# A two-layer graph network: the norms' last pass on ScalarE instead of VectorE, and new instruction queues

**Trace summary.** One profiled execution on the slowest core, in us unless ns is written; L12 is line 12 of the kernel. 1 busy time (PEld: TensorE's weight loads), 2 busy tenths in 40 slices (PEclk: granted clock), 3 DMA queues, 4 the chain that ended last, 5 costly groups with the idle time before them and its releaser, 6 DMA issues.

```text
span 3297.4 us, 77945 instructions
## 1 busy us (share of the span) xinstructions
PE 3113.3 (94%) x27108; PEld 2756.9 (84%) x27108; DVE 2724.4 (83%) x5234; ACT 2203.4 (67%) x5706; POOL 1883.6 (57%) x1481
## 2 busy tenths in 40 slices
PE   4899999999999999999999999999999999999997
PEld 3788888888888888888888888888888888888886
DVE  5588888888888888888888888888888888888873
ACT  2577667667667667667667667667667667667663
POOL 1356566566566566566556556556556556556554
PEclk9899999999999999999999999999999999999998
DMA  4000000000000000000000000000000000000000
GB/s 129 26 24 29 25 25 29 25 25 29 25 25 29 25 25 29 25 25 29 25 25 29 25 25 29 25 25 29 25 25 29 25 26 29 24 27 29 23 14 14
DMA packets 98857, 93.52 MB, mean 28 GB/s; under 512 B 9856, under 2 KB 98048, under 8 KB 98816
## 3 DMA queue, kind: packets, MB, share of 16 engines
q1 hardware_dynamic: 98816, 92.97, 9.5%
HBM read 76.17 MB, written 16.78 MB: 28 GB/s over the span
## 4 chain that ended last, share of the span: by engine, by line
issue 43%; POOL 27%; DVE 19%; PE 7%; ACT 1%; DVEq 1%; POOLq 1%; SPq 1%; DMA 0%; ACTq 0%
POOL hid_lo L956 10%; DVE norm L762 5%; POOL res L951 5%; POOL res L948 5%; DVE masked L819 5%; POOL norm L951 3%; POOL norm L948 2%; POOL rstd L939 2%; DVE s_least L810 2%; DVE stats L751 2%; DVE masked L775 1%; DVE norm L747 1%; DVE hT_lo L767 1%; POOL rec_wide L966 1%; PE ps_f L248 1%
## 5 line engine op out<-in xcount | busy, mean ns | idle before, releaser
L956 POOL TENSOR_TENSOR hid_lo<-hid_full,hid_hi 128x512 fp32r<-128x512 f32 x512 | 837.6, 1655 | 367.4 <-ACT hid_hi L600 366.2
L939 POOL TENSOR_TENSOR rstd<-vareps,neg_half 128x2 f32<-128x2 f32 x256 | 202.7, 792 | 809.4 <-DVE vareps L757 796.4
L248 PE MATMUL ps_f<-down_w_hi,hid_hi 128*128 128x256 f32 x2048 | 594.5, 290 | 0.6 <-POOL hid_lo L956 0.4
L250 PE MATMUL ps_f<-down_w_hi,hid_lo 128*128 128x256 f32 x2048 | 570.0, 278 | 0.0
L249 PE MATMUL ps_f<-down_w_lo,hid_hi 128*128 128x256 f32 x2048 | 569.5, 278 | 0.0
L615 ACT ACTIVATE prob<-ps,s_least 128x256 f32<-128x256 f32 x1024 | 469.5, 479 | 19.4 <-DVE s_least L810 18.5
L762 DVE TENSOR_SCALAR norm<-norm,meanvar,rstd 128x256 f32<-128x256 f32 x512 | 383.6, 790 | 116.8 <-POOL rstd L939 116.4
L819 DVE SCALAR_TENSOR_TENSOR masked<-adj_in,prob 128x1024 f32<-128x1024 int32 x256 | 422.5, 1670 | 20.1 <-ACT prob L623 20.0
L248 PEld LDWEIGHTS ps_f<-down_w_hi,hid_hi 128*128 128x128 f32 x2048 | 384.8, 188 | 32.1 <-issue 25.0
L249 PEld LDWEIGHTS ps_f<-down_w_lo,hid_hi 128*128 128x128 f32 x2048 | 386.1, 189 | 3.0
L250 PEld LDWEIGHTS ps_f<-down_w_hi,hid_lo 128*128 128x128 f32 x2048 | 386.1, 189 | 0.0
(11 more groups left out here) (157 smaller groups left out, 9401.4 us busy)
## 6 DMA issues: line engine op xcount, KB each, us to landing
adj_in<-adj_keys SPq DMA_DIRECT2D x128, 256.0 KB, 2.7
xT_in<-x_features SPq DMA_DIRECT2D x64, 256.0 KB, 2.7
norm<-x_nodes SPq DMA_DIRECT2D x64, 256.0 KB, 2.7
out_nodes<-norm SPq DMA_DIRECT2D x64, 256.0 KB, 2.1
raw_up<-L_w_ff SPq DMA_DIRECT2D x1, 1024.0 KB, 5.1
raw_down<-L_w_ff SPq DMA_DIRECT2D x1, 1024.0 KB, 7.9
raw_v<-L_Wv SPq DMA_DIRECT2D x4, 256.0 KB, 7.8
raw_up<-L_W SPq DMA_DIRECT2D x1, 1024.0 KB, 9.2
```

The lines of the kernel that those rows point to most:

```text
L248: nc.tensor.matmul(ps_out, left[0], right[0], start=first, stop=False)
L250: return nc.tensor.matmul(ps_out, left[1], right[0], start=False, stop=last)
L956: pool.tensor_tensor(hid[1][:, 2 * m:2 * m + 2, :], hid_full[:, 2 * m:2 * m + 2, :], value(hid[0][:, 2 * m:2 * m + 2, :]), ALU.subtract).t ...
```

**Timings so far.**

| what | before |
|---|---|
| device time, median of 3 (lowest to highest) | 3293.64 us (3292.21 to 3295.23) |
| the profiled execution: its own time, and its span | 3299.18 us, 3297.4 us |
| busy PE / PEld / DVE / ACT / POOL | 3113.3 / 2756.9 / 2724.4 / 2203.4 / 1883.6 us |
| the same, share of the span | 94 / 84 / 83 / 67 / 57% |
| mean granted clock of TensorE (1 is full speed) | 0.992 |
| DMA moved | 93.52 MB, mean 28 GB/s |
| chain that ended last: issue, POOL, DVE, PE | 43, 27, 19, 7% of the span |

**Task.**

```python
# layer 0: two GAT steps, norm, feed-forward, norm
h = _gat(x, adj, W1, a1); h = _gat(h, adj, W2, a2)
h = _layernorm(x + h, g_ln1, b_ln1)                                  # norm 0
x = _layernorm(h + relu(h @ w_ff1 + b_ff1) @ w_ff2 + b_ff2, g_ln2, b_ln2)   # norm 1
# layer 1: attention of 8 heads with 4 kinds of edges, norm, feed-forward, norm
attn = softmax((x @ Wq + bq) (x @ Wk + bk)^T / sqrt(32))
x = _ln(x + sum_r((attn * (adj == r)) @ (x @ Wv[r] + bv[r])) @ Wo + bo, g1, beta1)  # norm 2
out = _ln(x + gelu(x @ W1 + b1) @ W2 + b2, g2, beta2)                # norm 3

def _layernorm(x, g, b):
    mu, var = mean(x), mean((x - mu) ** 2)       # over the 256 features
    return (x - mu) * rsqrt(var + 1e-5) * g + b
```

**Patch.** The last pass of all four norms moves to ScalarE as `Identity(x * rstd + centre)`, with `centre = -mean * rstd` made by a small VectorE operation. The constant 1e-5 stands in a third column beside mean and variance, and a reduction over two columns adds it. The pieces are ordered anew in the bodies of all four computing engines, and the loop's turn is cut at another place. Operations that carry the same name are the same otherwise. The semaphore `prep_p` counts four more.

```diff
-        meanvar = [sb(f"meanvar{n}", [P, C, 2]) for n in range(4)]
+        meanvar = [sb(f"meanvar{n}", [P, C, 3]) for n in range(4)]
+        centre = [sb(f"centre{n}", [P, C]) for n in range(4)]
...
+        def act_norm_end(act, g, n):
+            act.wait_ge(*centre_set[n](g, 1))
+            for i in range(C):
+                act.activation(norm[n][:, i, :], norm[n][:, i, :], ACT.Identity, bias=centre[n][:, i:i + 1],
+                               scale=rstd[n][:, i:i + 1]).then_inc(norm_set[n].sem, 1)
...
         def dve_norm(dve, g, n):
...
-                dve.bn_aggr(meanvar[n][:, i, :], stats[n][:, i, :]).then_inc(mv_set[n].sem, 1)
+                dve.bn_aggr(meanvar[n][:, i, 0:2], stats[n][:, i, :]).then_inc(mv_set[n].sem, 1)
             dve.wait_ge(*mv_set[n](g, 2))
-            dve.tensor_scalar(vareps[n][:].unsqueeze(2), meanvar[n][:, :, 1:2], EPS, None, ALU.add).then_inc(ve_set[n].sem, 1)
+            dve.tensor_reduce(vareps[n][:], meanvar[n][:, :, 1:3], AX.X, ALU.add).then_inc(ve_set[n].sem, 1)

         def dve_norm_end(dve, g, n):
             dve.wait_ge(*rstd_set[n](g, 1))
-            for i in range(C):
-                dve.tensor_scalar(norm[n][:, i, :], norm[n][:, i, :], meanvar[n][:, i, 0:1], rstd[n][:, i:i + 1],
-                                  ALU.subtract, ALU.mult).then_inc(norm_set[n].sem, 1)
+            dve.scalar_tensor_tensor(out=centre[n][:].unsqueeze(2), in0=meanvar[n][:, :, 0:1], scalar=-1.0,
+                                     in1=rstd[n][:].unsqueeze(2), op0=ALU.mult, op1=ALU.mult).then_inc(centre_set[n].sem, 1)
...
         def pool_gat_setup(pool):
+            for n in range(4):
+                pool.memset(meanvar[n][:, :, 2:3], EPS).then_inc(prep_p.sem, 1)
```

The order of the pieces in a turn, before and after, for the engines with the most moves (a, b, c, d, e are the graphs as above; conditions left out; `...` between quoted stretches):

```diff
 pe_body
-up(a,0,0) prob_turn(b,0,0) prob_turn(b,0,1) up(a,0,1) scores(b,1) up(a,0,2) up(a,0,3) gat_rows(c) gat_cols(c)
-turn(d,2) down(a,0,0,0) gat_wh1(c,0) reach(b) down(a,0,0,1) v(b,0) down(a,0,1,0) flag(b) down(a,0,1,1)
-prob_turn(b,1,0) v(b,1) gat_mix(c,0) v_more(b) prob_turn(b,1,1) gat_wh1(c,1) av_all(b,0) turn(a,1) av_one(b,0) av_more(b,0)
-up(d,1,0) up(d,1,1) up(d,1,2) up(d,1,3) gat_mix(c,1) av_all(b,1) av_one(b,1) down(d,1,0,0) qk(a) down(d,1,0,1)
-av_more(b,1) scores(a,0) turn(c,0) down(d,1,1,0) down(d,1,1,1) wo(b)
+gat_mix(c,0) down(a,0,0,0) turn(d,2) gat_wh1(c,1) down(a,0,0,1) reach(b) down(a,0,1,0) v(b,0) flag(b) down(a,0,1,1)
+prob_turn(b,1,0) v(b,1) v_more(b) prob_turn(b,1,1) av_all(b,0) av_one(b,0) av_more(b,0) turn(a,1)
+up(d,1,0) up(d,1,1) gat_mix(c,1) up(d,1,2) up(d,1,3) av_all(b,1) down(d,1,0,0) qk(a) down(d,1,0,1) scores(a,0) turn(c,0)
+gat_rows(e) down(d,1,1,0) gat_cols(e) down(d,1,1,1) gat_wh1(e,0) av_one(b,1) av_more(b,1) up(c,0,0) wo(b)
+prob_turn(a,0,0) prob_turn(a,0,1) up(c,0,1) up(c,0,2) scores(a,1) up(c,0,3)
 dve_body, its last stretch
-least(a,0,0) turned(c,0) least(a,0,1) norm(d,3) norm_end(d,3) norm(b,2) adj_top(a) least(a,1,0) norm_end(b,2) mask(a,0)
-gat_wh12(e,0) turned(b,2)
+least(a,0,0) turned(c,0) least(a,0,1) gat_wh12(e,0) mask_more(b,1) norm(d,3) ao(b,1) gat_score(e,0) norm_end(d,3)
+adj_top(a) norm(b,2)
 dve_body, its first stretch
-least(b,1,1) reach(b) rec(b,0,0) rec(b,0,1) rec(b,1,0) gat_score(c,0) rec(b,1,1) v(b,0) gat_wh(c,0) gat_split(c,0)
-norm(a,1) gat_wh12(c,1) v(b,1) flag(b) v_more(b) norm_end(a,1) gat_score(c,1) turned(a,1)
+gat_wh(c,0) gat_split(c,0) norm_end(d,2) least(b,1,0) mask(b,0) gat_wh12(c,1) turned(d,2) rec(b,0,0) least(b,1,1)
+reach(b) rec(b,0,1) gat_score(c,1) rec(b,1,0) rec(b,1,1) v(b,0) norm(a,1) v(b,1) flag(b) v_more(b) gat_wh(c,1)
+mask_more(b,0) norm_end(a,1) gat_split(c,1) ao(b,0) turned(a,1)
 act_body: the new passes
+gat_exp(c,0) prob_turned(b,0,1) hidden(a,0,1) hidden(a,0,2) norm_end(d,2) hidden(a,0,3) turned(d,2)
...
+gat_exp(c,1) norm_end(a,1) ao(b,0) turned(a,1) hidden(d,1,0)
...
+qk(a) norm_end(c,0) turned(c,0) prob(a,0,0) prob(a,0,1) ao(b,1) gat_pre(e,0) gat_wh(e,0) hidden(c,0,0)
+norm_end(d,3) prob_turned(a,0,0)
```

More of the change, by code:

```diff
@@ L176, in adj_seq_kernel @@
         ve_set = [event(f"ve_set{n}", 1) for n in range(4)]
+        centre_set = [event(f"centre_set{n}", 1) for n in range(4)]
         rstd_set = [event(f"rstd_set{n}", 1) for n in range(4)]
@@ L489, in pe_body @@
             a, b, c, d, e = t + 1, t, t + 2, t - 1, t + 3
+            if gat:
+                pe_gat_mix(pe, c, 0)
+                if isinstance(t, int) and t == -2:
+                    pe_setup(pe)
             if ff0:
[L491 to L504, removed]
+                pe_down(pe, a, 0, 0, 0)
             if ff1:
                 pe_turn(pe, d, 2)
+            if gat:
+                pe_gat_wh1(pe, c, 1)
             if ff0:
-                pe_down(pe, a, 0, 0, 0)
-            if gat:
-                pe_gat_wh1(pe, c, 0)
+                pe_down(pe, a, 0, 0, 1)
             if att1:
@@ L513, in pe_body @@
             if ff0:
-                pe_down(pe, a, 0, 0, 1)
+                pe_down(pe, a, 0, 1, 0)
             if att1:
                 pe_v(pe, b, 0)
-            if ff0:
-                pe_down(pe, a, 0, 1, 0)
-            if att1:
                 pe_flag(pe, b)
@@ L525, in pe_body @@
                 pe_v(pe, b, 1)
[L526 to L530, removed]
                 pe_v_more(pe, b)
                 pe_prob_turn(pe, b, 1, 1)
-            if gat:
-                pe_gat_wh1(pe, c, 1)
-            if att1:
                 pe_av_all(pe, b, 0)
+                pe_av_one(pe, b, 0)
+                pe_av_more(pe, b, 0)
             if ff0:
                 pe_turn(pe, a, 1)
-            if att1:
-                pe_av_one(pe, b, 0)
-                pe_av_more(pe, b, 0)
             if ff1:
@@ L544, in pe_body @@
                 pe_up(pe, d, 1, 1)
+            if gat:
+                pe_gat_mix(pe, c, 1)
+            if ff1:
                 pe_up(pe, d, 1, 2)
                 pe_up(pe, d, 1, 3)
-            if gat:
-                pe_gat_mix(pe, c, 1)
             if att1:
                 pe_av_all(pe, b, 1)
-                pe_av_one(pe, b, 1)
             if ff1:
@@ L557, in pe_body @@
                 pe_down(pe, d, 1, 0, 1)
-            if att1:
-                pe_av_more(pe, b, 1)
             if ff0:
@@ L563, in pe_body @@
                 pe_turn(pe, c, 0)
+            if nxt:
+                pe_gat_rows(pe, e)
             if ff1:
                 pe_down(pe, d, 1, 1, 0)
+            if nxt:
+                pe_gat_cols(pe, e)
+            if ff1:
                 pe_down(pe, d, 1, 1, 1)
+            if nxt:
+                pe_gat_wh1(pe, e, 0)
+            if att1:
+                pe_av_one(pe, b, 1)
+                pe_av_more(pe, b, 1)
+            if gat:
+                pe_up(pe, c, 0, 0)
             if att1:
                 pe_wo(pe, b)
+            if ff0:
+                pe_prob_turn(pe, a, 0, 0)
+                pe_prob_turn(pe, a, 0, 1)
+            if gat:
+                pe_up(pe, c, 0, 1)
+                pe_up(pe, c, 0, 2)
+            if ff0:
+                pe_scores(pe, a, 1)
+            if gat:
+                pe_up(pe, c, 0, 3)
         def act_gat_pre(act, g, l):
@@ L656, in act_body @@
             if att1:
+                act_prob_turned(act, b, 0, 1)
+            if ff0:
+                act_hidden(act, a, 0, 1)
+                act_hidden(act, a, 0, 2)
+            if ff1:
+                act_norm_end(act, d, 2)
+            if ff0:
+                act_hidden(act, a, 0, 3)
+            if ff1:
+                act_turned(act, d, 2)
+            if gat:
+                act_gat_pre(act, c, 1)
+            if att1:
+                act_prob(act, b, 1, 0)
+                act_prob(act, b, 1, 1)
                 act_prob_turned(act, b, 1, 0)
             if gat:
-                act_gat_pre(act, c, 1)
+                act_gat_wh(act, c, 1)
+                act_gat_exp(act, c, 1)
+            if ff0:
+                act_norm_end(act, a, 1)
+            if att1:
+                act_ao(act, b, 0)
             if ff0:
                 act_turned(act, a, 1)
[L662 to L667, removed]
             if ff1:
@@ L677, in act_body @@
                 act_qk(act, a)
-            if att1:
-                act_ao(act, b, 1)
             if gat:
+                act_norm_end(act, c, 0)
                 act_turned(act, c, 0)
@@ L684, in act_body @@
                 act_prob(act, a, 0, 1)
+            if att1:
+                act_ao(act, b, 1)
+            if nxt:
+                act_gat_pre(act, e, 0)
+                act_gat_wh(act, e, 0)
+            if gat:
+                act_hidden(act, c, 0, 0)
+            if ff1:
+                act_norm_end(act, d, 3)
+            if ff0:
+                act_prob_turned(act, a, 0, 0)
         def dve_gat_in(dve, g):
@@ L859, in dve_body @@
             a, b, c, d, e = t + 1, t, t + 2, t - 1, t + 3
[L860 to L870, removed]
             if gat:
@@ L875, in dve_body @@
                     dve_setup(dve)
+            if ff1:
+                dve_norm_end(dve, d, 2)
```

(73 more changed lines are left out.)

**After the run.** The kernel now needs 3.4% less time.

The changed kernel takes 3180.36 us, the median of 4 runs (3177.55 to 3183.18), against 3294.30 us for the kernel before, run beside it (3292.21 to 3295.23). The ratio is 0.9655 with a 95% interval of 0.9638 to 0.9672: 114 us, or 3.5%, faster. The forecast was 3250 us.

A forecast was written before the change was run, and what follows sets the result against it. TensorE was taken to bound the kernel, waiting 87.4 us for VectorE; about half of that was to go, 3294 - 44 = 3250 us, with 3205 to 3325 us as the range.

The forecast's parts named there:

- TensorE's three recurring waits: TensorE waits for VectorE once per graph: norm 2's sum, norm 1's last pass, a small GAT copy; 35.7 + 30.0 + 21.7 us.
- the 87 us: TensorE's waits for VectorE in the steady stretch, 87.4 us in all; about half expected to go, the rest to reappear elsewhere.
- 48.9 us in 1500: TensorE's time not working in the steady stretch, 3.3%; claimed as all that any reordering can win there.
- some 240 us: ScalarE's expected time for the norms' 512 last passes at about 470 ns each; they took VectorE 383.6 us.
- The way to the other side: GAT score between norm 3 and norm 2's sum lengthens TensorE's wait, 0.6 to 1.6 us: 3355 us; slower by over 0.2%: 28%.

The follow-up runs named there:

- two placements on ScalarE: Kernel before, old queues, norms' last passes on ScalarE, constant by the reduction: 3335.85 us; with norm 3's and norm 2's passes later in ScalarE's queue: 3361.21 us.
- the first placement: Kernel before, old queues, reduction; ScalarE passes: norms 1, 0 before their transposes' copy, norm 2 before the fourth hidden part, norm 3 at turn's end: 3335.85 us.

**Why the prediction was wrong: half of the waits were to stay, and nearly all of them went.**

The main cause of the 114 us is the meeting of two parts: the passes off VectorE and queues made for that. TensorE's three recurring waits, 87.4 us before, are 9.5 us after, and its matmuls in 1500 us rise from 12776 to 13304. Of the 114 us, 70 hang on a third part, the reduction in place of the scalar add. Neither the move nor the queues gain anything alone:

| | old queues | new queues |
|---|---|---|
| passes on VectorE, constant by a scalar add | 3294 to 3298 us (before) | not run |
| passes on VectorE, constant by the reduction | 3291.35 us | 3464.93 us |
| passes on ScalarE, constant by a scalar add | not run | 3250.29 us |
| passes on ScalarE, constant by the reduction | 3335.85 and 3361.21 us (two placements on ScalarE) | 3180.36 us (the change) |

- **That TensorE bounds the kernel and waits for VectorE: right.** With the change TensorE is busy 1500.00 of 1500 us, and the chain that ended last is 95% TensorE.
- **That freeing VectorE lets the work queued behind a norm's last pass start sooner: right, and the main mechanism.** With idle passes of the same size, which nobody reads, added behind the centre operations of the changed kernel, it took 3394.38 us; with the real passes back on VectorE it took 3464.93 us. So about three quarters of what the move is worth in the new queues, 214 of 285 us, comes back when VectorE is merely kept busy, and 147.4 of the 181.9 us of TensorE's recurring waits there are for work queued behind the passes. The share is an estimate: the idle passes also made the centre operations in the norms' chains slower (846 instead of 432 ns in the mean). The remaining 71 us were not taken apart.
- **That about half of the 87 us would go and the rest turn up at other places (-44 us, 3250 us): this step failed.** It was a guess of one number for a change of two parts, where each part alone ends on the slow side: the new queues with the passes on VectorE are 167 us slower than the kernel before, the passes on ScalarE in the old queues 38 or 66 us slower. In place of half of the waits, nearly all went (87.4 to 9.5 us), and none turned up elsewhere once per graph. What TensorE has to do between a norm's parts in the new queues just covers a freed VectorE: norm 2's sum ends 0.4 us before TensorE needs it, and with the passes back it comes 1.54 us later after norm 3's sum (6.39 instead of 4.85 us). So the new queues either lose these waits or bring back more than there was (234.8 us with the passes back on VectorE). The waits did not move to ScalarE either, though ScalarE itself waits for a centre operation about as often in the changed kernel (70 times, 91.3 us) as in the old queues with the first placement (67 times, 117.3 us): TensorE waited for ScalarE's pass 6 times, 14.2 us in all, where in the old queues it waited for ScalarE at two to three places once per graph (48.8, 40.3 and 26.8 us in the first placement). Which pieces of the new order cover those waits was not tested.
- **That 48.9 us in 1500, about 100 us of the span, was all there was to win: a little too small.** 3.26% of 3294 us is 107 us, and 114 us were won. Idle time does not show all that was lost: between the two profiled executions, whose spans differ by 122 us, TensorE's idle time fell by 98 us (184.1 to 86.0), and its busy time for the same 27108 matmuls by another 24 us (3113.3 to 3089.4).
- **That adding the constant by a reduction changes nothing that counts: wrong.** In the new queues the scalar add in its place takes the kernel to 3250.29 us, which is 70 us of the 114. The add takes 0.85 us while GpSimd runs a pass, where the reduction takes 0.16; 0.31 us of that reach the centre operation and let GpSimd's next pass begin ahead of it, so that it takes 1.27 instead of 0.21 us, and TensorE waits 41.7 us for norm 1 and 29.5 us for a sum behind it. In the old queues the reduction is worth 6 us (3291.35 us, ratio 0.9984); there the collision passes on to the next operation, a masking one, whose mean rises from 679 to 1313 ns. That the 3250 us of the forecast are also the time of the change without the reduction is chance.
- **That ScalarE would need some 240 us for the passes: nearly.** It took 278.4 us, and ScalarE had room: 77% busy after, 67% before.
- **The way to the other side, two score reductions of 1.125 us ahead of norm 2's sum (3294 + 60 us, which is 3354 and not 3355): did not come.** At that place they take 0.42 us each. The mean of 1.125 us held collisions with GpSimd (180 of 256 took 1.23 to 1.54 us, the others 0.41 to 0.43), which is idle there in the new queues; the price was read from a mean over places that are not alike.

What stays open is which of the moved pieces matter most. The queues were changed as a whole, and no run moved single pieces of any engine's new queue, GpSimd's included.

**What to carry to other kernels.**

Where engines with in-order queues hand over to each other all the time, a new order and a shorter operation are one change: try them together, for each alone may be slower than nothing. When VectorE stands ahead of the bottleneck, look at its small operations too: read the longest and shortest duration of one operation, not its mean, and if they differ fivefold, look at what GpSimd does then; a form that does not collide (here a reduction in place of a scalar add) can be worth more than the large passes suggest. Count a bottleneck's gain by work done per time, matmuls in a stretch: here 24 of 122 us were lost inside its busy time.

**What the runs showed of the hardware that was not expected.**

- In the kernel before, 133 of the 256 scalar adds over two columns took 0.17 us, one of them begun during a GpSimd pass over 128x512. The other 123 took 0.60 to 0.93 us: each began during such a pass and ended 0.02 to 0.03 us after it. The reduction that does the same never waited: at most 0.16 us, though 122 of 256 began during one in the changed kernel. The centre operation over two columns took 0.15 to 0.21 us in 192 cases there and 0.72 to 1.25 us in 64, all begun during a pass. Such a wait lasts for the rest of GpSimd's pass; the size of the operation does not set it.
- Taking such a wait away does not make VectorE free: in the kernel before with the reduction alone, the next operation with two inputs in SBUF took the wait over, 84.1 instead of 43.5 us.
- A collision is decided by who comes first: in norm 1, 0.31 us of delay ahead of the centre operation cost 1.37 us at its end, for GpSimd's pass started 0.02 us before it instead of 0.15 us behind.
